# Attention written out, second scores two groups behind, and score stacks of 59 rows in halves of the partitions

## The diff under test

The first scores of group q now run beside the second scores of group q - 2, in every step one matmul of each kind in turn, and the loop is written out. A stack has 7 of the 9 products of parts (3, 3 and 1 for the three parts of the query): 56 rows, and 3 of the maxima. The stack of two heads of a group lies in partitions 0 to 58, that of the other two in 64 to 122; a second-score matmul reads one half while the first-score matmul beside it reads the other. The masks remain matmuls over 128 rows. A load covers two groups in 12 transfers (it was one group in 6), and the maxima of a group are moved by two transfers (it was one). Batch 1 is projected ahead of the groups.

```diff
-STACK = NPART * NPART * DH
+HALF = P // 2
+HH = H // 2
+SLOTS = (3, 3, 1)
+SLOT_ROW = (0, 24, 48)
+STACK = 56
 MAX_ROW = STACK
-    Qs = [sb(f"Qs{p}", [P, H, T], BF16, stacks) for p in range(2)]
-    Ks = [sb(f"Ks{p}", [P, H, T], BF16, stacks) for p in range(2)]
+    Qs = [sb(f"Qs{p}", [P, HH, T], BF16, stacks) for p in range(2)]
+    Ks = [sb(f"Ks{p}", [P, HH, T], BF16, stacks) for p in range(2)]
...
-    LOADS = 16 * 2 * NPART
+    LAG = 2
+    GROUPS = NG * B
+    LOADS = 16 * 2 * 2 * len(SLOTS)
-    ORDER = "22P122S122S122S122S11"
-    UNITS1 = [(0, range(0, 4), 4), (1, range(0, 4), 2), (2, range(0, 2), 1), (2, range(2, 4), 1),
-              (3, range(0, 2), 1), (3, range(2, 4), 1)]
+    ORDER = "BBPBSBBSBBSBBSB"
     UNITS2 = []
-    for h0 in (0, 2):
-        for h in (h0, h0 + 1):
-            UNITS2 += [[(h, 0, 0)], [(h, 1, 0), (h, 3, 384)]]
-        UNITS2.append([(h0, 2, 0), (h0 + 1, 2, 256)])
+    for j in range(2):
+        UNITS2 += [[(j, 0, 0)], [(2 + j, 0, 0)], [(j, 1, 0), (j, 3, 384)], [(2 + j, 1, 0), (2 + j, 3, 384)]]
+    UNITS2 += [[(0, 2, 0), (1, 2, 256)], [(2, 2, 0), (3, 2, 256)]]
+    UNITS1 = [[(0, 1, 0), (1, 1, 256)], [(0, 3, 0)], [(1, 3, 0)], [(0, 2, 0), (0, 0, 384)], [(1, 2, 0), (1, 0, 384)]]
+    def groups(group):
+        for q in range(GROUPS + LAG):
+            group(q)
...
+            def load_slots(k, m, u, par):
+                some = slice(HG * m, HG * (m + 1))
+                at = (HH * u + HG * m) * T
+                flat = parts_out[par][k].rearrange("s (d h) t -> d s (h t)", h=H)[:, :, at:at + HG * T]
+                for i, n in enumerate(SLOTS):
+                    rows = slice(HALF * u + SLOT_ROW[i], HALF * u + SLOT_ROW[i] + DH * n)
+                    src = flat[:, 0:n, :] if k else flat[:, i:i + 1, :].to_broadcast([DH, n, HG * T])
+                    sp.dma_start((Qs, Ks)[k][par][rows, some, :].rearrange("r h t -> r (h t)"), src).then_inc(qk_loaded, 16)
...
+            def step(q, n):
+                half, other = n % 2, 1 - n % 2
+                firsts, seconds, last1, last2 = [], [], None, None
+                if q < GROUPS:
...
+                    if n == 0 and q % 2 == 0:
+                        pe.wait_ge(qk_loaded, LOADS * (q // 2 + 1))
+                    if half == 0:
+                        pe.wait_ge(max_taken, N1 * q + (u + 1))
+                    first = s1_banks(q, u)[:, other, :]
+                    firsts = [(b % 2, 2 * g + j, ib, at) for j, ib, at in UNITS1[u]]
+                if q >= LAG:
+                    t = q - LAG
...
+                    if n == 0:
+                        pe.wait_ge(nm_moved, 32 * (t + 1))
...
+                    second = x_bank(t, n)
+                    seconds = [(b % 2, 2 * g + hh % 2, jb, at) for hh, jb, at in UNITS2[n]]
+                for k in range(2):
+                    for par, s, jb, at in seconds[k:k + 1]:
+                        lo, hi = HALF * half, HALF * half + MAX_ROW + NPART
+                        pe.matmul(second[:, at:at + T - jb * P], Ks[par][lo:hi, s, jb * P:(jb + 1) * P],
+                                  Qs[par][lo:hi, s, jb * P:T], start=(k == 0), stop=False, skip_group_check=True)
+                    for par, s, ib, at in firsts[k:k + 1]:
+                        lo, hi = HALF * other, HALF * other + STACK
+                        pe.matmul(first[:, at:at + (ib + 1) * P], Qs[par][lo:hi, s, ib * P:(ib + 1) * P],
+                                  Ks[par][lo:hi, s, 0:(ib + 1) * P], start=(k == 0), stop=False, skip_group_check=True)
+                if seconds:
...
+                    pe.matmul(dst, identb[:], mask, start=False, stop=True, skip_group_check=True).then_inc(s2_filled, 1)
+                if firsts:
...
+                    done = pe.matmul(dst, identb[:], mask, start=False, stop=True, skip_group_check=True)
+                    if half:
+                        done.then_inc(s1_filled, 1)
...
+            turn_x(1)
+            turn_xn(1)
+            project(1, 0)
+            project(1, 1)
...
+            def unit1(t, u):
                 dve.wait_ge(s1_filled, N1 * t + u + 1)
+                banks, top = s1_banks(t, u), nmax[t % 2]
+                if u == 0:
+                    last = dve.tensor_reduce(top[:, 1, :].rearrange("p (u j) -> p u j", u=2),
+                                             banks.rearrange("p u (j n) -> p u j n", j=2), AX_X, ALU.max, negate=True)
+                elif u < 3:
+                    last = dve.tensor_reduce(top[:, 3, u - 1:HG:2], banks, AX_X, ALU.max, negate=True)
                 else:
+                    dve.tensor_reduce(top[:, 2, u - 3:HG:2], banks[:, :, 0:3 * P], AX_X, ALU.max, negate=True)
+                    last = dve.tensor_reduce(top[:, 0, u - 3:HG:2], banks[:, :, 3 * P:], AX_X, ALU.max, negate=True)
+                last.then_inc(max_taken, 1)
```

More of the change, by code:

```diff
@@ L197, in fill_ones, with stacked, natural @@
         def fill_ones(eng, p):
-            eng.memset(Ks[p][FILL_ROW:FILL_ROW + 32, :, :].rearrange("p h t -> p (h t)").bitcast(mybir.dt.uint32),
-                       TWO_BF16_ONES).then_inc(ones_filled, 1)
+            for u in range(2):
+                rows = slice(HALF * u + 32, HALF * (u + 1))
+                eng.memset(Ks[p][rows, :, :].rearrange("p h t -> p (h t)").bitcast(mybir.dt.uint32),
+                           TWO_BF16_ONES).then_inc(ones_filled, 1)
+        def stacked(tile, u):
+            return tile.rearrange("p d (u g j) -> p u g j d", u=2, g=NG)[:, u]
+        def natural(tile, u):
+            return tile.rearrange("p (g u j d) -> p u g j d", g=NG, u=2, d=DH)[:, u]
         with nc.Block() as block:
@@ L292, in _ @@
                 dve.wait_ge(turned, 2)
-                dve.tensor_copy(WkP[:].rearrange("p d h -> p h d"),
-                                ps[:, 1, 0:P].rearrange("p (h d) -> p h d", d=DH))
+                for u in range(2):
+                    dve.tensor_copy(stacked(WkP[:], u), natural(ps[:, 1, 0:P], u))
                 dve.tensor_copy(WvT[:], ps[:, 1, P:2 * P])
@@ L299, in _ @@
                 dve.wait_ge(folded, 1)
-                dve.scalar_tensor_tensor(BD[:].rearrange("p d h -> p h d"),
-                                         ps[:, 2, 0:P].rearrange("p (h d) -> p h d", d=DH), SCALE, bdmask[:],
-                                         ALU.mult, ALU.mult).then_inc(copied, 1)
+                for u in range(2):
+                    for j in range(2):
+                        last = dve.scalar_tensor_tensor(stacked(BD[:], u)[:, :, j, :], natural(ps[:, 2, 0:P], u)[:, :, j, :],
+                                                        SCALE, natural(bdmask[:].rearrange("p h d -> p (h d)"), u)[:, :, j, :],
+                                                        ALU.mult, ALU.mult)
+                last.then_inc(copied, 1)
                 dve.tensor_scalar(col("ntd"), col("ntd"), -1.0, None, ALU.mult)
@@ L426, in attention, with x_bank @@
     N1, N2 = len(UNITS1), len(UNITS2)
-    def x_bank(b, g, u):
-        if isinstance(b, int) and b == B - 1:
-            return WIDE[(N2 * g + u) % len(WIDE)]
+    def x_bank(t, u):
+        if t >= GROUPS - LAG:
+            return WIDE[(N2 * (t - (GROUPS - LAG)) + u) % len(WIDE)]
         return X2[u % 2]
[L434 to L438, removed]
@@ L440, in one, with s1_banks @@
-    def one(b):
[L441 to L459, removed]
+    def s1_banks(t, u):
+        return A[(N1 * t + u) % 2]
@@ new lines, in one, with stage, turned_x, projected @@
+    def one(b):
+        return slice(b, b + 1)
+    def groups(group):
+        for q in range(GROUPS + LAG):
+            group(q)
+    def stage(q, first):
+        b, late = divmod(q - first, NG)
+        return b if late == 0 and 1 <= b < B else None
+    def turned_x(q):
+        return stage(q, -6)
+    def projected(q):
+        return stage(q, -5)
+    def yn_batch(q):
+        return (q - 8) // NG if q >= 8 and q % NG == 0 else None
+    def out_batch(q):
+        return (q - 9) // NG if q >= 9 and q % NG == 1 else None
@@ L481, in store_parts @@
                 for k in range(2):
[L482 to L518, removed]
+                    store_part(k, b % 2)
@@ new lines, in load_qk, with move_nm @@
+            def load_qk(w):
+                b, m = divmod(w, 2)
+                if b >= 2:
+                    sp.wait_ge(s2_filled, N2 * 2 * (w - NG + 1))
+                sp.wait_ge(parts_stored, 32 * (b + 1))
+                sp.wait_ge(qk_loaded, LOADS * w)
+                for u in range(2):
+                    for k in range(2):
+                        load_slots(k, m, u, b % 2)
+            def move_nm(t):
+                b, g = divmod(t, NG)
+                sp.wait_ge(nm_copied, t + 1)
+                wait(sp, nm_moved, 32 * t)
+                for u in range(2):
+                    rows = slice(HALF * u + MAX_ROW, HALF * u + MAX_ROW + NPART)
+                    sp.dma_start(Qs[b % 2][rows, 2 * g:2 * g + 2, :],
```

(217 more changed lines are left out.)

215 lines of the change are left out of this document (71 added, 144 removed).

## The program it belongs to

```python
def _L0_attn_ref(x, Wq, bq, Wk, bk, Wv, bv, Wo, bo, Wq_lsr, Wk_lsr):   # 16 heads of 8, rank 32
    q = split_heads(x @ Wq.T + bq); k = split_heads(x @ Wk.T + bk); v = split_heads(x @ Wv.T + bv)
    q_lr = jnp.einsum('bhtd,hdr->bhtr', q, Wq_lsr)
    k_lr = jnp.einsum('bhtd,hdr->bhtr', k, Wk_lsr)
    scores = jnp.einsum('bhir,bhjr->bhij', q_lr, k_lr) * scale
    scores = jnp.where(causal_mask, -inf, scores)
    attn = jax.nn.softmax(scores, axis=-1)
    y = jnp.einsum('bhij,bhjd->bhid', attn, v)
    return y.transpose(0, 2, 1, 3).reshape(Bq, Tq, D_MODEL) @ Wo.T + bo

h = _layernorm(x, axis=-1) * (1 + ca) + sa
x = x + ga * _L0_attn_ref(h, ...)
```

## The kernel as it stood

| | |
|---|---|
| median of three runs | 856.46 us |
| the profiled execution | 855.57 us, span 853.4 us |
| granted TensorE clock, mean | 0.914 of full |
| TensorE busy | 693.2 us (81%) |
| VectorE busy | 562.7 us (66%) |
| ScalarE busy | 426.0 us (50%) |
| first maxima (L888), 192 reductions | 196.5 us |
| exponentials (L817), 320 | 172.8 us |
| first scores (L607), 512 matmuls | 119.2 us |
| second scores (L629), 512 matmuls | 111.9 us |
| mask of the first scores (L609), 352 | 90.6 us |
| product with V (L652), 1024 | 76.6 us |

### One profiled run, no edit

How to read it: one execution, slowest core, us unless ns; L and a number is a source line. 1 busy time by engine, 2 the same in 40 slices (tenths; PEclk the granted TensorE clock), 3 DMA queues, 4 the chain that set the end, 5 groups by cost and what they waited for, 6 DMA issues and landing times. The chain is left out here.

```text
span 853.4 us, 14188 instructions
## 1 busy us (share of the span) xinstructions
PE 693.2 (81%) x4327; PEld 405.3 (47%) x4327; DVE 562.7 (66%) x1214; ACT 426.0 (50%) x788; POOL 266.0 (31%) x372
## 2 busy tenths in 40 slices
PE   3547999999996999999847769899934578888876
PEld 2324666665654565666426644356622233333332
DVE  3347778777774777776038857756635778888860
ACT  0101576666664666666733322167712346666665
POOL 6413030303030303100034417600025456666440
PEclk9997799999998999999985559999976779999999
DMA  5023222222222131210043001123210000000000
GB/s 114 19 87 102 78 90 76 86 79 82 84 70 70 58 106 58 94 59 4 2 136 139 0 0 52 51 70 84 75 37 13 13 13 25 26 25 25 13 13 25
DMA packets 42608, 47.96 MB, mean 56 GB/s; under 512 B 7008, under 2 KB 35568, under 8 KB 42544
## 3 DMA queue, kind: packets, MB, share of 16 engines
q1 hardware_dynamic: 38000, 42.65, 16.3%
q0 software_dynamic: 2496, 4.42, 1.8%
q10 hardware_dynamic: 2048, 0.05, 0.2%
HBM read 30.83 MB, written 15.88 MB: 55 GB/s over the span
## 5 line engine op out<-in xcount | busy, mean ns | idle before, releaser
L888 DVE TENSOR_REDUCE nmax<-ps 128x4 f32<-128x512 f32 (+2 forms) x192 | 196.5, 1041 | 80.3 <-PE ps L609 80.1
L817 ACT ACTIVATE PR<-ps 128x512 f32<-128x512 f32 x320 | 172.8, 597 | 64.5 <-PE ps L633 42.0
L607 PE MATMUL ps<-Ks,Qs 72*128 72x384 bf16 (+3 forms) x512 | 119.2, 319 | 13.5 <-DMA Ks<-qk_parts 12.2
L629 PE MATMUL ps<-Qs,Ks 75*128 75x512 bf16 (+3 forms) x512 | 111.9, 302 | 6.6 <-issue 6.6
L609 PE MATMUL ps<-mask,identb 128*128 128x128 bf16 (+2 forms) x352 | 90.6, 257 | 0.0
L652 PE MATMUL ps<-PR,Vg 128*32 128x512 f32 (+3 forms) x1024 | 76.6, 440 | 3.6 <-issue 3.6
L1689 PE MATMUL ps<-relu,Wc 128*128 128x512 f32 x128 | 67.0, 631 | 14.0 <-ACT relu L1758 13.5
L607 PEld LDWEIGHTS ps<-Ks,Qs 72*128 72x128 bf16 x512 | 46.3, 103 | 50.0 <-issue 25.4
L1620 POOL DMA_INDIRECT back<-sorted_out,pos_i x32 | 33.8, 1055 | 84.1 <-POOLq L1080 75.6
L629 PEld LDWEIGHTS ps<-Qs,Ks 75*128 75x128 bf16 x512 | 45.4, 99 | 27.6 <-issue 9.1
L652 PEld LDWEIGHTS ps<-PR,Vg 128*32 128x32 f32 x1024 | 30.7, 110 | 46.4 <-issue 41.0
(11 more groups left out here) (267 smaller groups left out, 1401.9 us busy)
## 6 DMA issues: line engine op xcount, KB each, us to landing
Qs<-qk_parts SPq DMA_DIRECT2D x96, 96.0 KB
Ks<-qk_parts SPq DMA_DIRECT2D x96, 96.0 KB
qk_parts<-part SPq DMA_DIRECT2D x16, 384.0 KB, 3.2
sorted_in<-zeros_m SPq DMA_DIRECT2D x4, 660.0 KB, 8.3
tin<-sorted_in SPq DMA_DIRECT2D x40, 66.0 KB, 2.0
sorted_out<-tout SPq DMA_DIRECT2D x20, 128.0 KB, 1.8
x_in<-in_L_attn_x_dram SPq DMA_DIRECT2D x8, 256.0 KB, 2.9
out_dram<-y_out SPq DMA_DIRECT2D x8, 256.0 KB, 2.3
```

Of the source, the lines that this page charges most:

```text
L607: pe.matmul(banks[:, k, j, :], Qs[par][0:STACK, h, ib * P:(ib + 1) * P], Ks[par][0:STACK, h, 0:n], start=(j == 0), stop=False, skip_group_ ...
L629: pe.matmul(bank[:, at:at + T - jb * P], Ks[par][0:MAX_ROW + NPART, h, jb * P:(jb + 1) * P], Qs[par][0:MAX_ROW + NPART, h, jb * P:T], star ...
L817: act.activation(dst, src, ACT.Exp).then_inc(exp_done, 1)
L888: dve.tensor_reduce(dst, banks, AX_X, ALU.max, negate=True).then_inc(max_taken, 1)
```

## On the chip

Run time went up by 1.1%.

The changed kernel took a median of 864.84 us (863.3 to 867.31, four runs) against 856.59 us: a ratio of 1.0106 with a 95% interval of 1.0064 to 1.0147. It is about 1% slower. The profiled execution took 863.3 us, its span is 861.6 us against 853.4.

A forecast was written before the change was run, and what follows sets the result against it. TensorE was taken as the attention stage's bound, busy 58.88 of 60 us. Terms summed as 20 + 15 - 20 + 7 + 15 - 5 = 32 us less, discounted a little for waits to 828 us, range 800 to 864.

The forecast's parts named there:

- the term for waits between engines: Whole kernel: the summed 32 us saving was discounted "a little" for waits between engines, giving 828 us.
- a mixed group of 9.5 to 11.5 us, likeliest 10.25: Attention groups with both score kinds: from 10.75 us to likeliest 10.25; thirty at 0.5 us less save 15 us.
- first and second scores run beside each other: TensorE in mixed groups: score kinds in opposite row halves overlap, taking at most 2.2 us off a group.
- a turn between half and whole rows: TensorE in mixed groups: some 20 changes of array form at 0.05 to 0.15 us each, 1 to 3 us a group.
- the two groups fewer at the start: Start of attention: two groups of first scores alone instead of four, at some 10 us each, save about 20 us.
- a later start: Ahead of the groups: a larger first load and batch 1 projected there cost about 5 us.
- the end saves 15 us: End of attention: two groups of second scores alone instead of four, at 7.5 us each, save about 15 us.
- the loop's jump: Stretch with the jump back: writing out the loop takes away most of 6.6 us missing TensorE busy time, summed as 7.
- The strongest way to slower: Mixed groups: halves hardly overlap or switches expose weight loads; group 12 us, kernel about 880; slower overall had chance 0.18.

## Looking back

### Why the prediction was wrong

The prediction was 828 us with a range of 800 to 864 and a forecast of faster; measured were 864.84 us, 1% slower. Within 2% that counts as the same, which had a chance of 0.13.

The main cause of the outcome is a wait that the change makes: ScalarE copies the bank that TensorE's transposes and projections share only after one exponential too many, and TensorE stands idle until it can write that bank again. With those copies moved one exponential earlier and nothing else changed the kernel took 829.17 us, 35.7 us less and 3.1% faster than before the change. The reverse edit in the kernel before, two places of copies one exponential later, took it from 854.4 to 910.1 us and put the same waits into its trace.

The step that failed is the term for waits between engines. The prediction summed "a mixed group of 9.5 to 11.5 us, likeliest 10.25" from TensorE's columns and turns alone, came to 32 us less, that is 824.5 us, and then wrote "of which I discount a little for waits between engines": 3.5 us, to 828. A mixed group measured 11.34 us, a mean over 29 groups, inside that range but 1.1 us above the likeliest, which over thirty groups is 33 of the 37 us missed; with the copies placed right it measured 10.29 us. The waits were not little: 23.6 us in 300 in the trace, and 35.7 us by moving the copies.

Where they come from: TensorE issues transposes and projections in slots between the steps that fill the score banks. The new order puts its first slot after three steps, and the copy stands after the fourth exponential, so the copy waits for a step that is issued after the slot. In the old order the fourth second score was issued before that slot. This was to be read in the two orders: which exponential the copy stands behind, and whether TensorE issues that one's score before or after the slot. The prediction didn't look.

Point by point:

- That first and second scores run beside each other, at most 2.2 us a group: right. They start at the same 251.90 us, and with both in the same half a mixed group took 1.7 us more; the kernel took 930.03 us, 10.6 of the 65 us more being a fallen clock.
- That a turn between half and whole rows costs 0.05 to 0.15 us, some 20 turns and 1 to 3 us a group: right. Each shows as 0.10 to 0.11 us in the timeline, which makes about 2 us a group, as much as the overlap saves. With half rows alone in the old order, up to 42 turns a group and nothing beside anything, the kernel took 997.05 us. With half-row masks, so that a step has no turn and its two masks run side by side, and with zeros for the masks, it took 807.76 us instead of 829.17 (copies earlier in both).
- That the two groups fewer at the start save 20 us and a later start costs 5: close. The first product with V is 15.3 us earlier, after a first score that is 3.1 us later. The 10 us a group were read at a granted clock of 0.71, and this stretch ran at 1.00 after the change, which the prediction didn't foresee.
- That the end saves 15 us: mis-sized. The last four groups took 30.0 us before, the last two 22.0 us after, so 8 us were saved. In one of the two the granted clock was at half its level for a part, and the product with V took 4.50 us instead of 2.36; with the copies earlier the two took 17.3 us and 12.8 were saved.
- That the loop's jump gives back 7 us: close. Its group was 8.4 us longer than its like and no group is now.
- The strongest way to slower was a failing overlap, or a weight load exposed by each switch, with a mixed group of 12 us and the kernel at about 880. The overlap didn't fail. The weight loads are exposed at a turn, 0.10 us each in the trace, but no more than the turn's 0.1 us that the sum already had, and the loss went away with no turn removed, by the copies alone.

With the copies right the kernel came to 829.17 us, near the 828 predicted. That shows that the other terms were roughly sized; it doesn't save the forecast, which was for the kernel as written.

### What to carry to other kernels

When work is reordered on one engine, go through every engine that answers it in program order and ask of each copy what stands ahead of it: here one exponential in the wrong place cost 36 us, more than the 27 us by which the change is faster once the copies stand right. Half-row matmuls of two kinds do run beside each other, but count the turns to whole rows: at 0.1 us each, two turns undo what an overlap of 512 columns (0.21 us) saves, so whatever else accumulates into the same bank, such as a mask, should use the same form. A busy share that falls on the engine that was full, 58.88 to 54.25 of 60 us, while no other fills, is a sign that the order and not the work sets the pace; here the table of waits named the copy.

### What the runs showed of the hardware

A bf16 matmul of 56 or 59 rows that follows one of 128 rows, or stands before it, costs 0.10 to 0.11 us on top of its columns, at the full granted clock; between matmuls of 128 and of 72 rows no such gap shows (0.16 us after 384 columns, 0.06 us after 128), and none between 56 or 59 and 64 rows (0.21 us after 512 columns). At such a turn the weight load of the next matmul starts with that matmul, 0.01 us ahead, where between matmuls of 72, 75 and 128 rows it starts up to 0.22 us ahead; it takes 0.10 us. Two bf16 score matmuls of 59 and 56 rows in opposite halves start at the same time, and in the same half 0.22 us apart. In the kernel after, the granted clock fell for part of the last 20 us of the attention (0.91 over 400 to 430 us), after two waits of TensorE for the shared bank, of 0.76 and 0.73 us, at 420 and 422 us; the product with V then took 4.50 us for 2.36. No such fall shows in the last groups of the run with the copies earlier (intervals of 8.7 and 8.6 us). But waits for the bank are not shown to be the cause: with both scores in the same half the clock fell to 0.50 over 225 to 230 us after TensorE had been busy 5.00 of 5 us over 215 to 220 and 4.23 over 220 to 225, and the changed kernel, with such waits all through, held 1.00 from 100 to 420 us. Nothing was run on it.
